# Attention with relative positions: the result stores move to GpSimd's queue, and TensorE takes its tiles in pairs

## What was changed

Three things are edited. The function `store` and its waits go from SyncE's program to a new program of GpSimd; a store counts on the semaphore `otout`, and when all 17 of a group have landed GpSimd raises `outfree`, on which VectorE and ScalarE wait before they write `rsum` and `pvt` again. TensorE's order in a group changes from one tile of scores and one of values in turn to two of each in turn. In the last stage one semaphore, `rden`, is merged into another, with the same order of work.

```diff
-            def store(gg):
-                sp.wait_ge(S["rsum"], START + gg * 4 + 4)
-                for c in range(4):
-                    for l in range(4):
-                        dst = bass.AP(dr["rel"].tensor, gg * (P * P) + (4 * c + l) * P, [[DK, HH], [DK * P, 8], [1, DK]])
-                        sp.dma_start(dst, rsum[32 * c + l:32 * c + 32:4]).then_inc(S["otout"], 16)
-                sp.wait_ge(S["pvt"], START + gg + 1)
-                sp.dma_start(dr["pv"][ds(gg, 1)].rearrange("g p n -> p (g n)"), pvt[:]).then_inc(S["otout"], 16)
...
                 if ahead:
                     head(gg + 1, 1 - g2, ahead - 1)
-                store(gg)
...
-            sp.wait_ge(S["otout"], START + 272 * NG)
...
                 i, g, j2 = gg % NI, gg + 1, 1 - g2
-                for m in range(NI - NX):
-                    if ahead and 0 < m < NI - NX - 1:
-                        scores(pe, g, g % NI, j2, m + 1)
+                for m in range(0, NI - 4, 2):
                     values(pe, gg, i, g2, m)
+                    values(pe, gg, i, g2, m + 1)
+                    if ahead:
+                        scores(pe, g, g % NI, j2, m + 2)
+                        scores(pe, g, g % NI, j2, m + 3)
+                values(pe, gg, i, g2, NI - 4)
                 if ahead:
-                    for m in range(NI - NX, NI):
-                        scores(pe, g, g % NI, j2, m)
+                    scores(pe, g, g % NI, j2, NI - 2)
+                    scores(pe, g, g % NI, j2, NI - 1)
                 values(pe, gg, i, g2, NI - 3)
...
-                act.wait_ge(S["otout"], START + gg * 272)
+                act.wait_ge(S["outfree"], START + gg)
...
+        @block.gpsimd
+        def _(pool):
+            def store(gg):
+                pool.wait_ge(S["rsum"], START + gg * 4 + 4)
+                for c in range(4):
+                    for l in range(4):
+                        dst = bass.AP(dr["rel"].tensor, gg * (P * P) + (4 * c + l) * P, [[DK, HH], [DK * P, 8], [1, DK]])
+                        pool.dma_start(dst, rsum[32 * c + l:32 * c + 32:4]).then_inc(otout, 16)
+                pool.wait_ge(S["pvt"], START + gg + 1)
+                pool.dma_start(dr["pv"][ds(gg, 1)].rearrange("g p n -> p (g n)"), pvt[:]).then_inc(otout, 16)
+
+            with pool.Fori(0, NG) as gg:
+                store(gg)
+                pool.wait_ge(otout, gg * 272 + 272)
+                pool.sem_inc(S["outfree"], 1)
+            pool.wait_ge(otout, 272 * NG)
...
-                dve.wait_ge(S["otout"], START + gg * 272)
+                dve.wait_ge(S["outfree"], START + gg)
```

More of the change, by code:

```diff
@@ L959, in phase_attend @@
         "tables split k0 k1 k2 k3 q0 q1 qbd_load0 qbd_load1 qbd v0 v1 v2 v3 scored stored "
-        "mxd turned mcol mbp mb sub prob used rsum pvs pvq pvt otout").split()}
+        "mxd turned mcol mbp mb sub prob used rsum pvs pvq pvt outfree").split()}
+    otout = sem("f_otout")
     def slot(g2, k):
@@ L1342, in phase_out @@
     tp = ps("t6", [P, 2, CH * P])
-    S = {n: sem("g_" + n) for n in "weights load0 load1 added rden normed turned evac proj biased gated out store0 store1".split()}
+    S = {n: sem("g_" + n) for n in "weights load0 load1 added normed turned evac proj biased gated out store0 store1".split()}
     xv, gv, ov = (t.rearrange("(c a p) n -> p c a n", a=CH, p=P) for t in (ins["x"], dr["g"], ins["out"]))
@@ L1380, in turn @@
                 u = ch % 2
-                pe.wait_ge(S["normed"], ch + 1)
+                pe.wait_ge(S["normed"], 2 * ch + 2)
                 for k in range(2):
@@ L1409, in normalise @@
                 nc.vector.reciprocal(rden[:, u].rearrange("p a f h -> p (a f h)").unsqueeze(2),
-                                     pv[:, u].rearrange("p a f h d -> p (a f h) d")[:, :, DK:DK + 1]).then_inc(S["rden"], 1)
-                dve.wait_ge(S["rden"], ch + 1)
+                                     pv[:, u].rearrange("p a f h d -> p (a f h) d")[:, :, DK:DK + 1]).then_inc(S["normed"], 1)
+                dve.wait_ge(S["normed"], 2 * ch + 1)
                 flat = num[:, u].rearrange("p a f h d -> p (a f h) d")
```

## The program it belongs to

```
scores = einsum('bhld,bhrd->bhlr', Q, K) * scale
scores = scores + einsum('bhld,lrd->bhlr', Q, rel_k)
attn = softmax(scores)
out = einsum('bhlr,bhrd->bhld', attn, V) + einsum('bhlr,lrd->bhld', attn, rel_v)
return out @ Wo.T + bo
```

## Where the time went without the edit

| | before |
|---|---|
| median of three executions | 5686.95 us (5682.66 to 5694.18) |
| profiled execution: time, span | 5685.41 us, 5683.4 us |
| TensorE matmuls busy | 3479.5 us, 61% |
| VectorE busy | 3134.8 us, 55% |
| ScalarE busy | 2304.2 us, 41% |
| GpSimd busy | 201.2 us, 4% |
| mean granted TensorE clock, share of full | 0.798 |

### Its profile

How to read it: one execution, slowest core, us unless ns; L and a number is a source line. 1 busy time by engine, 2 the same in 40 slices (tenths; PEclk the granted TensorE clock), 3 DMA queues, 4 the chain that set the end, 5 groups by cost and what they waited for, 6 DMA issues and landing times. The chain is left out here.

```text
span 5683.4 us, 214700 instructions
## 1 busy us (share of the span) xinstructions
PE 3479.5 (61%) x90020; PEld 2850.7 (50%) x90020; DVE 3134.8 (55%) x3712; ACT 2304.2 (41%) x2601; POOL 201.2 (4%) x212
## 2 busy tenths in 40 slices
PE   4756540566666666666666666666666566666742
PEld 2334330455556554555555555555555455555632
DVE  4655427655555555555555565555556655555632
ACT  1112111444444444444444444444445444444520
POOL 0112220000000000000000000000000000000000
PEclk9877765778888877788888777888887778888876
DMA  5651122432323223322232233322223222223233
GB/s 106 156 149 59 49 91 77 126 82 77 81 81 82 81 79 85 83 79 80 77 81 80 80 84 83 82 79 79 79 80 81 81 80 78 80 79 80 77 90 118
DMA packets 617267, 487.99 MB, mean 86 GB/s; under 512 B 253750, under 2 KB 486447, under 8 KB 615941
## 3 DMA queue, kind: packets, MB, share of 16 engines
q1 hardware_dynamic: 608902, 461.89, 30.1%
q0 software_dynamic: 3072, 6.10, 0.3%
q10 hardware_dynamic: 4224, 4.19, 0.2%
HBM read 397.16 MB, written 77.23 MB: 83 GB/s over the span
## 5 line engine op out<-in xcount | busy, mean ns | idle before, releaser
L1258 DVE TENSOR_TENSOR mxr<-mxr,slots 128x1024 f32<-128x1024 f32 x896 | 1096.6, 1224 | 1532.8 <-ACT slots L1196 1516.7
L1196 ACT ACTIVATE slots<-spp 128x1024 f32<-128x1024 f32 x1024 | 1034.1, 1023 | 1695.8 <-PE spp L980 1688.8
L980 PE MATMUL spp<-qst,kt 102*128 102x64 bf16 x16384 | 824.4, 204 | 1254.9 <-DMA kt<-in_sel 992.5
L980 PEld LDWEIGHTS spp<-qst,kt 102*128 102x128 bf16 x16384 | 652.7, 104 | 1483.0 <-issue 1255.4
L1269 DVE TENSOR_TENSOR slots<-slots,mb 128x1024 f32<-128x1024 f32 x960 | 1138.7, 1219 | 16.1 <-ACT slots L1196 16.0
L1200 ACT ACTIVATE slots<-slots 128x1024 f32<-128x1024 f32 x1024 | 1058.9, 1050 | 209.4 <-DVE slots L1269 204.8
L989 PE MATMUL spp<-qbd,tks 128*128 128x64 f16 x23040 | 871.4, 201 | 18.4 <-issue 18.2
L989 PEld LDWEIGHTS spp<-qbd,tks 128*128 128x128 f16 x23040 | 822.6, 103 | 22.2 <-issue 20.8
L1028 PE MATMUL pvps<-slots,vt 128*17 128x128 f32 x16384 | 740.5, 299 | 114.5 <-issue 103.1
L1020 PE MATMUL ro<-tvs,slots 128*32 128x64 f32 x30720 | 611.7, 233 | 220.8 <-ACT slots L1200 112.2
L1020 PEld LDWEIGHTS ro<-tvs,slots 128*32 128x32 f32 x30720 | 513.5, 118 | 282.4 <-issue 258.7
(11 more groups left out here) (167 smaller groups left out, 2194.5 us busy)
## 6 DMA issues: line engine op xcount, KB each, us to landing
kt<-k_parts SPq DMA_DIRECT2D x1024, 192.0 KB
vt<-v_rows SPq DMA_DIRECT2D x1024, 68.0 KB, 1.9
qbd<-q_pair SPq DMA_DIRECT2D x128, 256.0 KB
kt<-in_sel SPq DMA_DIRECT2D x1024, 12.0 KB
relative_sums<-rsum SPq DMA_DIRECT2D x1024, 4.0 KB
v_rows<-vs SPq DMA_DIRECT2D x48, 272.0 KB, 3.6
q_parts<-part SPq DMA_DIRECT2D x96, 128.0 KB, 2.0
k_parts<-part SPq DMA_DIRECT2D x96, 128.0 KB, 2.0
```

Of the source, the lines that this page charges most:

```text
L980: last = nc.tensor.matmul(out[:, half, :, h, :], kt[:, m % NK, h * P:(h + 1) * P], qst[:, g2, h * P + half * 64:h * P + half * 64 + 64], s ...
L1196: nc.scalar.activation(slot(g2, SCORE[m]), spp[:, m % 2], ACT.Copy).then_inc(S["stored"], 1)
L1258: nc.vector.tensor_tensor(mx[:], mx[:], slot(g2, SCORE[m]), ALU.max).then_inc(S["mxd"], 1)
```

## Timing with the edit

The edit saved 15.4% of the run time.

The kernel after took 4813.09 us (median of four, 4807.48 to 4817.72) against 5690.32 us for the kernel before in the same runs: a ratio of 0.8459, 95% interval 0.8445 to 0.8474, or 877 us less.

What follows compares the result with a forecast made beforehand. No engine filled the attention stage; a once-a-group wait for late key tiles was on the path. 5687 - 813 - 60 - 30 + 60 = 4844 us; predicted 4845 us, 8 times in 10 between 4690 and 5000.

Steps and rivals of the forecast that it cites:

- The main cause: Attention stage, SyncE's queue: sixteen small stores hold up the next key tiles' loads; moving them saves 63 x 12.9 = 813 us.
- The clock's share: TensorE after each group's stall: it runs at a lower clock for some microseconds; estimated gain 1 us a group, 60 us.
- The pairing: Head of a group on TensorE: the second tile's values fill a wait, 0.5 us a group, 30 us gained.
- The time taken back: Attention stage: busier engines meet more often and SyncE's loop-end gap may partly stay; 1 us a group, 60 us added.
- GpSimd carried the stores: GpSimd's queue, attention stage: 17 stores take an estimated 17 to 25 us of a group of about 55.
- The rival: GpSimd's scattered stores cost 4.5 us each, 76.5 us for 17, setting the group: about 6160 us; chance of slower 0.06.

## Looking back

### Why the prediction was right

**The main cause was the one forecast.** The prediction said that sixteen small stores in SyncE's queue held up the loads behind them once in each group, and that this wait would go nearly whole, 12.9 us x 63 = 813 us. The key wait fell by 772 us (992.5 to 220.7 us, 203 us of the rest being the tables' wait at the start). With the stores moved alone, the kernel took 0.856 of the time before; with the sixteen stores made one store of the same 1024 pieces and left on SyncE, 0.8613; with the old sixteen on SyncE and the tiles in pairs, 0.98. So 14.4 of 15.4 per cent come from the time in which SyncE issued sixteen transfers, 14.4 to 15.6 us a group, and not from the bytes or the queue's writes. The term was 5% too high: 25 us because the sum of a window with 29 groups was shared among the 28 waits in it (the page over the whole stage gives 12.5 us a group), and most of the rest because 18 us of the wait stayed.

The Trainium skill, "DMA: Bandwidth & Descriptors", section "Issuing engines are not separate DMA queues", says that issuing from several engines only saves the sequencer's time to initiate, which is usually small beside the DMA. The first half fits these runs (0.8613 with one store left on SyncE, 0.856 with all on GpSimd); here the time to initiate sixteen stores was 14.4 us in a group of 69, and taking it away was nearly the whole gain.

The smaller terms can be read from TensorE's time in the attention stage, from 1110 us to the last sums of the stage, in us. The chips on which these four traces were taken differ by up to 0.4%, so differences of under some 20 us say little.

| | before | stores moved alone | stores moved, tiles in pairs | tiles in pairs alone |
|---|---|---|---|---|
| length | 4355 | 3565 | 3484 | 4250 |
| waits for loads | 799 | 38 | 24 | 739 |
| waits for ScalarE | 293 | 292 | 214 | 229 |
| waits for VectorE | 109 | 107 | 82 | 75 |
| idle, no cause shown | 295 | 365 | 470 | 381 |
| matmuls busy | 2859 | 2759 | 2689 | 2820 |

**The clock's share was forecast somewhat low.** Forecast: 60 us. With the stores moved alone, TensorE's matmuls took 100 us less busy time in the stage (2859 to 2759) for the same instructions. In the kernel before, the granted clock and the busy times around the stall (window, length, busy us of PE, PEld, DVE, ACT, POOL, clock, DMA share, GB/s) were:

```profile
3026.00:3042.00 16.00, 0.56 (x17) 0.29 (x6) 0.60 (x1) 0.29 (x1) 0.00 (x0) 0.65 0.13 34
3042.00:3055.00 13.00, 12.85 (x388) 11.28 (x388) 4.90 (x4) 6.36 (x7) 0.00 (x0) 0.77 0.47 127
3055.00:3068.00 13.00, 10.36 (x333) 9.34 (x322) 7.93 (x9) 5.78 (x7) 0.00 (x0) 1.00 0.42 119
```

TensorE idled, its clock fell, and the first 13 us of work ran at a mean of 0.77. Sixteen score products took 1.03 us right after the stall (at 3041.80) and 0.64 us seven microseconds later:

```profile
3049.04 0.64 PE L980 MATMUL spp<-qst,kt 102*128 102x64 bf16 x16
```

The two levels of the clock are 1.2 and 2.4 GHz, as the Trainium skill, "TensorE: Matmul & The Clock Gate", section "What's actually happening", states. The trace agrees as far as it goes: the mean of 0.77 lies between half and full, and the products took 1.6 times as long at first. That the 100 us are the clock's is argued from these rows; no run holds the clock alone.

**The pairing was undersized.** Forecast: 0.5 us a group, 30 us, from a wait at the head of the group. Measured: 0.0101 in ratio, 57 us, with the stores moved, and 0.02 with the stores where they were. The step that failed is the place. With the stores moved, putting only the values of tile 1 ahead of the scores of tile 2, at the head of a group, brought about 0.003; putting only the scores of tile 13 ahead of the values of tile 12, at its end, about 0.002. TensorE's wait for ScalarE falls from 2.7 to 1.5 us a group only with the full order; over the stage the full order saves 78 us of waits for ScalarE and 25 of waits for VectorE. Its busy time falls by 70 us as well, but its idle time without a shown cause grows by 105.

**The time taken back came, but not from where it was put.** The prediction kept 60 us for engines that meet more often and for SyncE's pause at the turn of its loop. With the stores moved alone, TensorE's waits for ScalarE and VectorE did not rise (293 to 292 and 109 to 107 us). The pause is still there, 5.3 us, and TensorE works on through it, as the loads run about 5.5 us ahead. It had cost time before because it came on top of the stores: the hold-up of 20.9 us cost 15.4 us, one of 16.8 us without the pause cost 11.25 us, and with one store in place of sixteen one of 7.2 us, pause and all, cost 1.13 us. What rose, by 70 us, is TensorE's idle time in gaps for which the profile shows no cause (295 to 365). Its size is near the 60 us; what makes these gaps stays open.

So the forecast of 4845 us against 4813 owes part of its closeness to small errors that offset each other: the first term 41 us too large and the last 10 too small, against the clock 40 and the pairing 27 too small.

**GpSimd carried the stores with ease.** Each was taken to cost about 1 us, from indirect writes. It was 0.67 us (sixteen in 10.8 us); GpSimd was 17% busy in the stage, and done some 40 us before the next group. The rival, stores of 4.5 us each that would bind the group, had no row behind its 4.5 us and was off by a factor of seven.

### What to carry to other kernels

In a queue that issues in order, count the time from the last load ahead of a block of stores to the first behind it, and subtract the lead of the loads: the rest is what the consumer waits (20.9 us held cost 15.4, and 16.8 cost 11.25, with a lead of 5.5). Three cures were measured, each as the time over that of the kernel before: an idle engine's queue (0.856), one transfer in place of sixteen (0.8613; it changes the layout of the stored sums), and the stores spread among the loads (0.9056). The last is weak where the queue itself has little slack. A wait can change its name with the order of the work, from the key tile to the value tile, and keep its length.

### What the runs showed that was not expected

A store of 4 KB from 8 partitions in 64 pieces took SyncE 0.90 us each in a row (14.44 / 16), 0.73 us alone between loads, and GpSimd 0.67 us in a row, while all 1024 pieces in one store from 128 partitions took SyncE 0.43 us, half of what one of the sixteen took. The Trainium skill, "DMA: Bandwidth & Descriptors", section "Issuing engine by pattern", holds the sync and scalar path to be generally faster; for issuing these stores in a row the measurement is the other way round. What makes a small store from few partitions dear on SyncE was not tried. On GpSimd's queue the same 1088 stores of the stage also made fewer packets for about the same bytes: SyncE's queue lost 82,944 (608,902 to 525,958) and GpSimd's gained 35,840 (3,072 to 38,912). This is not what brought the gain, as the one store on SyncE kept 601,734 packets there and took 0.8613.

The pairs of tiles gained about twice as much with the stall in place (0.02) as without it (0.010). With the stall in place TensorE's waits for loads fell by 60 us over the stage (799 to 739), without it by 14 (38 to 24); its waits for ScalarE and VectorE fell by about 100 us in both cases. So most of the difference lies in the stall itself, about 0.9 of the 1.8 us a group.
